# First columns split before the barrier, expert ends overlapped, normalising one group later

**Trace summary.** One profiled execution on the slowest core, in us unless ns is written; L12 is line 12 of the kernel. 1 busy time (PEld: TensorE's weight loads), 2 busy tenths in 40 slices (PEclk: granted clock), 3 DMA queues, 4 the chain that ended last, 5 costly groups with the idle time before them and its releaser, 6 DMA issues.

```text
span 1256.6 us, 26506 instructions
## 1 busy us (share of the span) xinstructions
PE 1143.3 (91%) x8368; PEld 1003.0 (80%) x8369; DVE 695.6 (55%) x2068; ACT 454.6 (36%) x774; POOL 789.8 (63%) x582
## 2 busy tenths in 40 slices
PE   6884899999999999829999999999999999897995
PEld 5664899999999999727777778888888888675774
DVE  5784777777777777727542222332323232386776
ACT  3785234333433343312221233333333333223232
POOL 6896987878787876100767954668645630375651
PEclk9997999999999999859999999999999999898998
DMA  8897456576657662851998567546545533567852
GB/s 279 285 292 211 108 147 194 166 214 183 196 163 212 181 195 91 277 203 50 344 371 293 215 219 245 190 163 222 195 158 197 171 108 109 184 177 249 267 171 67
DMA packets 111129, 250.22 MB, mean 199 GB/s; under 512 B 12385, under 2 KB 12385, under 8 KB 108497
## 3 DMA queue, kind: packets, MB, share of 16 engines
q1 hardware_dynamic: 98224, 187.48, 47.1%
q0 software_dynamic: 12832, 61.88, 14.3%
HBM read 152.94 MB, written 96.37 MB: 198 GB/s over the span
## 4 chain that ended last, share of the span: by engine, by line
PE 70%; POOL 10%; DVE 8%; issue 4%; DMA 4%; ACT 2%; SPq 1%; POOLq 0%; DVEq 0%; ACTq 0%
PE ps L803 26%; PE ps L693 19%; PE ps L748 7%; PE ps L707 6%; POOL o_g L1560 5%; PE ps L761 3%; PE ps L793 3%; PE ps L648 2%; POOL a_diag L1431 2%; POOL n_rstd L1442 2%; PE ps L680 2%; PE ps L785 1%; DMA x_columns<-c_nT 1%; DMA a_xT<-in_x_segments_columns 1%; DMA m_xTl<-x_columns 1%
## 5 line engine op out<-in xcount | busy, mean ns | idle before, releaser
L693 PE MATMUL ps<-c_kvh,c_gh 128*128 128x256 f32 (+1 forms) x640 | 200.8, 314 | 8.0 <-DVE c_za L1120 4.9
L803 PE MATMUL ps<-e_ws,e_xTh 128*128 x632 | 204.7, 405 | 3.2 <-DVE e_xTl L1090 2.3
L1476 POOL TENSOR_TENSOR c_kvl<-c_kv,c_kvh 128x2304 fp32r<-128x2304 f32 x31 | 160.2, 5167 | 60.9 <-ACT c_kvh L879 60.9
L748 PE MATMUL ps<-m_xTh,e_ws 128*128 128x512 f32 x512 | 165.1, 401 | 33.1 <-DVE m_xTl L1090 26.0
L693 PE MATMUL ps<-c_kvh,c_gl 128*128 128x256 f32 (+1 forms) x640 | 189.9, 297 | 0.0
L693 PE MATMUL ps<-c_kvl,c_gh 128*128 128x256 f32 (+1 forms) x640 | 189.7, 296 | 0.0
L1522 POOL TENSOR_TENSOR e_ws<-e_w,one 128x3072 fp32r<-128x3072 f32 x17 | 90.1, 5301 | 120.5 <-PE ps L803 118.5
L748 PEld LDWEIGHTS ps<-m_xTh,e_ws 128*128 128x128 f32 x512 | 99.2, 194 | 56.0 <-issue 26.7
L803 PEld LDWEIGHTS ps<-e_ws,e_xTh 128*128 128x128 f32 x632 | 113.7, 190 | 25.0 <-issue 4.2
L693 PEld LDWEIGHTS ps<-c_kvh,c_gh 128*128 128x128 f32 x640 | 121.7, 190 | 9.8 <-issue 4.1
L803 PE MATMUL ps<-e_ws,e_xTl 128*128 x316 | 125.2, 396 | 0.0
(11 more groups left out here) (168 smaller groups left out, 2388.9 us busy)
## 6 DMA issues: line engine op xcount, KB each, us to landing
e_w<-in_weights POOLq DMA_DIRECT2D x18, 1536.0 KB, 7.3
sorted_rows<-zeros SPq DMA_DIRECT2D x16, 1280.0 KB, 6.2
e_x<-sorted_rows SPq DMA_DIRECT2D x79, 256.0 KB, 2.8
sorted_results<-m_x SPq DMA_DIRECT2D x79, 256.0 KB, 2.1
c_kT<-in_ctx SPq DMA_DIRECT2D x32, 384.0 KB, 7.1
a_xT<-in_x_segments_columns SPq DMA_DIRECT2D x32, 256.0 KB, 4.5
a_x<-in_x_segments SPq DMA_DIRECT2D x32, 256.0 KB
x_reversed<-a_x SPq DMA_DIRECT2D x64, 128.0 KB, 3.6
```

The lines of the kernel that those rows point to most:

```text
L693: last = nc.tensor.matmul(acc, a[:, u % 4, g], b[:, u % 2, m, lo:hi], start=(n == 0), stop=(n == 3 * (NC - c) - 1))
L748: last = nc.tensor.matmul(ps[:, 4 + 2 * (j % 2) + w, :], a, b[:, :, c], start=(n == 0), stop=(n == 3 * NC - 1))
L803: last = nc.tensor.matmul(bank, a[:, c * P:(c + 1) * P], b, start=(n == 0), stop=(n == 3 * rows - 1))
L1476: nc.gpsimd.tensor_tensor(c_kvl[:, u % 2], c_kv[:, u % 2], c_kvh[:, u % 2].bitcast(F32), ALU.subtract).then_inc(c_kvld, 1)
```

**Starting point.**

| | before |
|---|---|
| time, median of 3 runs | 1257.91 us (1256.4 to 1260.71) |
| the profiled execution: time, span | 1258.15 us, 1256.6 us |
| TensorE (PE) busy, share of span | 1143.3 us, 91% |
| VectorE (DVE) busy | 695.6 us, 55% |
| ScalarE (ACT) busy | 454.6 us, 36% |
| GpSimd (POOL) busy | 789.8 us, 63% |
| chain that ended last | PE 70%, POOL 10%, DVE 8%, issue 4%, DMA 4% |

**Task.**

```python
x = _layernorm(x + dilated_attention(x))              # x: 16 x 256 x 512
x = _layernorm(x + long_convolution(ctx, ctx, x))     # 32 heads, by FFT
# feed-forward, flat = x as 4096 x 512 rows
logits = flat @ router_w.T                            # 16 experts
scores = softmax(logits)
_, topk_idx = top_k(logits + router_bias, 2)
topk_scores = take_along_axis(scores, topk_idx)       # normalised to sum 1
for e in range(16):
    h = silu(flat @ Wu[e]) * (flat @ Wg[e])           # 512 -> 256
    out = out + combine[:, e:e + 1] * (h @ Wd[e])     # 256 -> 512
out = out + silu(flat @ Su[0]) * (flat @ Sg[0]) @ Sd[0]   # shared expert, 512 -> 512
x = _layernorm(x + out)
```

**Patch.** The first group's columns are loaded into the second slot of m_x while the last heads of the convolution are still at work, and split ahead of the barrier; the rows of the second group, which were loaded there, are loaded behind it. The wait for the last stores of columns moves behind the barrier (c_xr moves behind c_n and c_nT in memory). The first sorted tile is transposed ahead of the last down product of the fourth group; the first columns of the last stage are split inside the last steps of the sorted tiles. In the last stage the normalising of a group is done between the silu steps of the next group, all splits of the next group's columns come at the head of the down products, and the orders of the adds, statistics, scales and gathers change with that.

```diff
@@ -98,7 +98,7 @@
         i = (k - 1) * PER + j
         return i if j < PER and i < EARLY else None
 
-    DIRECT = (0, BEFORE)
+    DIRECT = (BEFORE,)
 
     def late_tile(k, j):
         return (BEFORE + k - 1) * GT + j
@@ -110,9 +110,10 @@
     for k in range(1, AFTER + 1):
         for j in range(SC):
             gathered += [late_tile(k, j)] + ([early_tile(k, j)] if early_tile(k, j) is not None else [])
-        judged += early_tiles(k) + [late_tile(k, j) for j in range(GT)]
+        lt, et = [late_tile(k, j) for j in range(GT)], early_tiles(k)
+        judged += [lt[0], et[0], lt[1], et[1], lt[2], et[2], et[3], lt[3]]
         for j in range(GT):
-            finished += ([early_tile(k, j)] if early_tile(k, j) is not None else []) + [late_tile(k, j)]
+            finished += [early_tile(k, j), late_tile(k, j)]
     assert sorted(gathered) == sorted(finished) == list(range(NT))
 
     x_rows = x.rearrange("b n d -> (b n) d")
@@ -191,9 +192,9 @@
             return c_scope.enter_context(nc.sbuf_tensor(name, shape, dt))
 
         CR = 8
-        c_xr = sbc("c_xr", [P, CR, D])
         c_n = sbc("c_n", [P, 4, D])
         c_nT = sbc("c_nT", [P, 2, D])
+        c_xr = sbc("c_xr", [P, CR, D])
         c_qT = sbc("c_qT", [P, 2, NC, EXT * B])
         c_za = sbc("c_za", [P, NC, 3, W])
         c_zb = sbc("c_zb", [P, NC, ND - 2, W])
@@ -383,6 +384,16 @@
 
             return 4 + u % 2 if isinstance(h, int) and h >= H - 3 else 1
 
+        def first_columns(j):
+
+            return m_x[:, 1, j]
+
+        def columns_of(g, j):
+
+            if g == 0:
+                return first_columns(j).rearrange("p (c t) -> p c t", c=NC)
+            return m_xTl[:, j].bitcast(F32) if g in DIRECT else m_cols[:, j]
+
         def rows_of_head(dram_rows, h):
 
             return dram_rows.rearrange("(b h i) d -> h i b d", b=B, i=DH)[bass.ds(h, 1)].rearrange(
@@ -512,11 +523,15 @@
                 if i == 0:
                     for n in range(4):
                         sp.wait_ge(x_out[n], X2_OUT + 32)
+                    for n in range(2):
+                        sp.wait_ge(xT_in[n], XT_OUT + 32)
                     for n in range(AR):
                         sp.wait_ge(x_in[n], LAST_IN)
                 if i >= 0:
                     for t in range(2 * i, 2 * i + 2):
-                        load_tile(t)
+                        if t < GT:
+                            sp.dma_start(first_columns(t), x2T[t]).then_inc(xT_in[2], 16)
+                            load_tile(t)
                         stage(t)
 
             def store_columns(h, u, r):
@@ -524,14 +539,15 @@
                 sp.dma_start(x2T[bass.ds(h, 1)].rearrange("o p w -> (o p) w"), c_nT[:, u % 2]).then_inc(xT_in[u % 2], 16)
 
             pipelined(sp, H, CR, [(load_head, 0), (store_x2, 7), (store_columns, 7), (clear_sorted, 7), (load_first, 5)])
+            after_conv(sp)
             for u in range(2):
                 sp.wait_ge(xT_in[u], XT_LAST)
-            after_conv(sp)
             for u in range(4):
                 sp.wait_ge(x_out[u], X2_OUT + 16 * H // 4)
 
 
-            load_columns_of(0)
+            sp.wait_ge(m_xTld, GT)
+            load_group(1)
             load_columns_of(1)
             for g in range(2, BEFORE):
                 store_group(g - 2)
@@ -580,9 +596,10 @@
             for u in range(XR):
                 sp.wait_ge(e_sto[u], 16 * len(range(u, NX, XR)))
             load_group(BEFORE + 1)
+            load_columns_of(BEFORE + 1)
             for n, t in enumerate(finished):
                 if n % (2 * GT) == 0:
-                    k = n // (2 * GT) + 1
+                    k = n // (2 * GT) + 2
                     if BEFORE + k < GROUPS:
                         load_columns_of(BEFORE + k)
                 sp.wait_ge(o_ym, n + 1)
@@ -763,8 +780,18 @@
                         n += 1
                 last.then_inc(m_y, 1)
 
+            def sorted_T(t, u, r):
+                pe.wait_ge(e_xin[u], (r + 1) * 16)
+                wait(pe, e_xTld, t - 1)
+                for c in range(NC):
+                    last = nc.tensor.transpose(ps[:, u % 2, c * P:(c + 1) * P],
+                                               e_x[:, u, c * P:(c + 1) * P], ident[:])
+                last.then_inc(e_xT, 1)
+
             def group_down(g, at):
                 for j in range(GT):
+                    if g == BEFORE - 1 and j == GT - 1:
+                        sorted_T(0, 0, 0)
                     down(g, j, at)
 
             for g in range(BEFORE):
@@ -785,14 +812,6 @@
                     last = nc.tensor.transpose(ps[:, 4 + u % 2, c * P:(c + 1) * P],
                                                e_h[:, u % 2, c * P:(c + 1) * P], ident[:])
                 last.then_inc(e_hT, 1)
-
-            def sorted_T(t, u, r):
-                pe.wait_ge(e_xin[u], (r + 1) * 16)
-                wait(pe, e_xTld, t - 1)
-                for c in range(NC):
-                    last = nc.tensor.transpose(ps[:, u % 2, c * P:(c + 1) * P],
-                                               e_x[:, u, c * P:(c + 1) * P], ident[:])
-                last.then_inc(e_xT, 1)
 
             def product(bank, high, low, off, row0, rows):
                 n = 0
@@ -806,8 +825,8 @@
                 return last
 
             def sorted_up_gate(t, u, r):
-                if isinstance(t, int) and t == 0:
-                    pe.wait_ge(m_ad, EARLY)
+                if isinstance(t, int) and t < 2:
+                    pe.wait_ge(m_ad, EARLY - 1 + t)
                 ready = pe.value_load(r_wait[0:1, bass.ds(t, 1)], min_val=1, max_val=E)
                 off = pe.value_load(r_off[0:1, bass.ds(t, 1)], min_val=0, max_val=(WR - 1) * 2 * WS)
                 pe.wait_ge(e_wld, ready)
@@ -822,7 +841,11 @@
                 product(ps[:, 6 + u % 2, :], e_hTh[:, u % 2], e_hTl[:, u % 2], off, NC, FC).then_inc(e_yp, 1)
 
             pe.wait_ge(r_done, 1)
-            pipelined(pe, NX, XR, [(sorted_T, 0), (sorted_up_gate, 1), (hidden_T, 2), (sorted_down, 3)])
+            def later_T(t, u, r):
+                if not (isinstance(t, int) and t == 0):
+                    sorted_T(t, u, r)
+
+            pipelined(pe, NX, XR, [(later_T, 0), (sorted_up_gate, 1), (hidden_T, 2), (sorted_down, 3)])
 
 
             pe.wait_ge(e_yc, NX)
@@ -931,25 +954,26 @@
                     nc.scalar.activation(e_ws[:, at + 2 * WS + piece:at + 3 * WS], e_w[:, 1, piece:WS], ACT.Copy
                                          ).then_inc(m_wh, 1)
 
-            def high_ahead(h, u, r):
-
-                if isinstance(h, int) and h >= H - 3:
-                    shared_high(h - (H - 3))
-
-            pipelined(act, H, CR, [(but_first(kv_high), 1), (copy_logits, 7), (copy_x2T, 6), (copy_q, 1),
-                                   (c_normalise, 5), (but_first(squares), 0), (high_ahead, 5)])
-
-            after_conv(act)
-
             def tile_high(g, j):
                 act.wait_ge(xT_in[2 + g % 2], XT_OUT + (g // 2 + 1) * GT * 16)
                 wait(act, m_ug, g * SC)
-                cols = m_xTl[:, j].bitcast(F32) if g in DIRECT else m_cols[:, j]
-                nc.scalar.activation(m_xTh[:, j], cols, ACT.Copy).then_inc(m_xThd, 1)
+                nc.scalar.activation(m_xTh[:, j], columns_of(g, j), ACT.Copy).then_inc(m_xThd, 1)
 
             def group_high(g):
                 for j in range(GT):
                     tile_high(g, j)
+
+            def high_ahead(h, u, r):
+
+                if isinstance(h, int) and h >= H - 3:
+                    shared_high(h - (H - 3))
+                if isinstance(h, int) and h == H - 1:
+                    group_high(0)
+
+            pipelined(act, H, CR, [(but_first(kv_high), 1), (copy_logits, 7), (copy_x2T, 6), (copy_q, 1),
+                                   (c_normalise, 5), (but_first(squares), 0), (high_ahead, 5)])
+
+            after_conv(act)
 
             def silu(g, j):
                 act.wait_ge(m_ug, g * SC + (j + 1))
@@ -964,9 +988,10 @@
                 act.wait_ge(e_win[0], 16)
                 for u in range(4):
                     act.wait_ge(x_out[u], X2_OUT + 16 * H // 4)
+                for u in range(2):
+                    act.wait_ge(xT_in[u], XT_LAST)
                 nc.scalar.activation(e_ws[:, 0:WS], e_w[:, 0], ACT.Copy).then_inc(e_whd, 1)
 
-            group_high(0)
             act.wait_ge(r_sh, 1)
             nc.scalar.activation(r_q[:], r_q[:], ACT.Exp).then_inc(r_ex, 1)
             act.preload_act_table(ACT.Silu)
@@ -1008,7 +1033,12 @@
                 wait(act, e_sto[u], r * 16)
                 nc.scalar.activation(e_y[:, u], ps[:, 6 + u % 2, :], ACT.Copy).then_inc(e_yc, 1)
 
-            pipelined(act, NX, XR, [(sorted_high, 0), (sorted_silu, 1), (hidden_high, 2), (copy_result, 3)])
+            def columns_high(t, u, r):
+                if isinstance(t, int) and t >= NX - GT:
+                    tile_high(BEFORE, t - (NX - GT))
+
```

(128 more changed lines are left out.)

**Predicted.** Two places were taken to decide: the turn from convolution to shared expert, and TensorE's waits in the last stage. Savings of 21 + 14 + 4 + 2 = 41 us gave 1217 us, range 1204 to 1236.

**After the run.** The edit saved 2.7% of the run time.

The changed kernel took 1223.4 us (median of 4 runs, 1222.23 to 1224.76) against 1257.47 us: a ratio of 0.9725, 95% interval 0.9706 to 0.9744. The profiled execution's span is 1221.2 us against 1256.6 us, 35.4 us less.

| instant | before | after | earlier by |
|---|---|---|---|
| last transpose of the convolution | 519.4 | 520.0 | -0.7 |
| first shared product | 556.25 | 535.62 | 20.6 |
| first sorted product | 699.0 | 677.1 | 21.9 |
| end of the sorted tiles' products | 1082.5 | 1058.7 | 23.8 |
| first product of the last stage | 1086.44 | 1059.40 | 27.0 |

The account below looks back on a forecast made before the run.

Parts of the forecast that it names:

- The first turn: Convolution to shared expert: early column loads and splits start the first shared product near 535 us, 21 us less.
- The wait for the column stores: At the convolution's end: the barrier waits for column stores; moving this behind it is part of the 21 us.
- The turn to the sorted rows: At the start of the sorted tiles: the earlier first transpose of the sorted rows gives about 2 us.
- The last stage: Last stage: of TensorE's 21.2 us of waits 14 us go, and some 4 us of slow clock with them.
- The slow clock: Last stage: TensorE runs partly at the lower clock after idle time; some 4 us of that go.
- a rest that stays: Last stage: VectorE, 29.4 us busy in a group of 38, keeps the rest of the waits beyond 14 us.
- That normalising held the next silu, and so all the waits of the last stage: Last stage: ScalarE holds the next silu behind normalising, and that behind GpSimd's scales; TensorE waits 21.2 us in all.
- one later group for all four: Last stage: a group was taken as 38 us with 33.8 us of busy TensorE.
- The way to a slower end: Last stage's VectorE work bunched, gathers behind late scales, four groups each 5 us longer, first turn nothing: 1275 us; chance 0.03.

**Why the prediction was right, and where a term was off.**

Forecast were 1217 us, 41 us less, in a range of 1204 to 1236; measured were 1223.4 us, 34 us less. The main cause is the first turn, the way from the convolution to the shared expert: with the first columns loaded and split inside the convolution, the wait for the column stores moved behind the barrier, and all else as before, the kernel took 1238.4 us against 1257.9, 19.5 of the 34 us. Another 7.0 us are the trailing of the normalising by a group: with that alone put back the changed kernel took 1230.4 us. The rest, about 7.5 us, is left by difference, if the parts simply add up; the earlier splits at both ends of the sorted tiles and the new orders on VectorE and GpSimd were not run alone.

- **The first turn, forecast 21 us: right.** TensorE's first shared product moved from 556.25 to 535.62 us. What sets it now is the copy of the last head's columns (to 533.4 us), its logits and the barrier. That everything behind moves with it held too: with this part alone the first sorted product came 20.4 us earlier, the last stage's first product 20.2, the end 19.9.
- **The wait for the column stores, counted as a part of it: worth little, and nothing that shows in the time.** With the wait back ahead of the barrier the changed kernel took 1223.7 us. From the convolution's last transpose to the first shared product 36.9 us passed before, 17.9 with the wait put back and 15.6 in the changed kernel. So 19.0 of these 21.3 us come with the early columns: their load (11.15 us, with the split behind it) leaves the chain, and the last store lands in 4.07 us (7.85 before). The moved wait is worth 2.3 us at that point; at the end of the span 0.5 us of it were left, in a profiled execution whose convolution had ended 1.0 us earlier.
- **The turn to the sorted rows, forecast 2 us: somewhat low.** From the first shared product to the end of the sorted tiles TensorE gained 3.2 us. A wait of 2.3 us ahead of the first sorted product went, one of 0.7 us for the rows themselves came, and the granted clock over the first 101 us of sorted tiles is 1.00 where it was 0.98.
- **The last stage, forecast 18 us (14 of waits, 4 of slow clock): this step failed in its size.** Its start and four groups gave 14.2 us, and the tail behind the last product grew from 11.1 to 13.7 us, so 11.6 were left. The waits of TensorE that the forecast counted did go: at the stage's first product 3.9 to 0.7 us, for the hidden products 7.1 to 0.6, for their low parts 9.8 to 3.1, together 16.4 us. The slow clock gave more than forecast: the granted clock rose from 0.92 to 0.96 in the groups to 1.00, and TensorE's busy time over the four fell from 141.7 to 134.5 us, by 7.2 us. But the wait for VectorE's add of the shared result grew from 0.4 to 9.9 us, so about 7 us of the 14 were left. The forecast took VectorE's load as a rest that stays; it did not ask what in the new order stands ahead of that add. Four splits (2.5 us) and two expert adds (1.5 us) stand there, though TensorE needs none of them before the next group. With VectorE adding the shared result first in each down product, and the same work, the kernel took 1215.7 us, and that wait 3.1 us. These 7.7 us are about the 6.4 us by which the forecast was missed. What lengthened the tail no run shows: VectorE's last add starts 2.8 us behind the last product (0.1 before), but with the add put first the tail was 14.7 us.
- **That normalising held the next silu, and so all the waits of the last stage: right, but at one boundary only.** With normalising put back into its own group TensorE waited once for the hidden products, 6.7 us, at the first boundary between groups; GpSimd makes its gathers there one behind the other from the start of the stage, about 1.25 us apart, and the scales come behind them. The Trainium skill (GPSIMD Engine Reference, Key points) says that indirect DMAs can be issued from GpSimd only. The trace agrees as far as it goes: all 64 gathers of the changed kernel's last stage stand on GpSimd, 1001 ns each in the mean. The wait for the low parts did not come back (3.0 us in that run, 9.8 before), so its going does not hang on the place of the normalising, and with the first turn alone it was still 9.6 us. Before, VectorE spent 5.2 us on each round of a hidden product in the third group without a gap, four expert adds and a statistic among it; the change takes the statistics out of these rounds. That this is what took the wait away is likely and not shown, as it was not run alone. The forecast had also taken one later group for all four; the groups before took 37.1, 44.6, 39.0 and 38.3 us.
- **The way to a slower end** (VectorE's adds, splits and statistics bunched in the down products, gathers behind late scales, each group 5 us longer, the first turn worth nothing: 1275 us, where these terms make 1276 to 1278). The bunching came true as 9.9 us of waiting, but the four groups became 11.0 us shorter together, and at the first turn no transfer stands in the chain any more.

The Trainium skill (Perfetto Trace Analysis, Optimization Strategy) says that a gap which repeats can mean too few buffers for the next tile. The trace agrees in part: TensorE's waits of 1.5 to 2.1 and of 1.2 us come back in three groups, and are for a PSUM bank to be emptied; but with the same two banks another order on VectorE took away 6.8 of 9.9 us.

**What to carry to other kernels.**

At a barrier between stages, follow the first transfer of the next stage back: if its data is ready long before, load and prepare it inside the old stage, into memory that the old stage does not use; here that was 19.5 us, of which the wait moved behind the barrier beside it accounts for some 2 us at the most. When work moves between phases of an engine that takes its instructions in the order of the program, list what then stands ahead of the instruction that frees a buffer for the busiest engine, and put that instruction first; here VectorE's order alone was worth 7.7 us. Read every period of a repeated stage: one group of four did not stand for the others (37.1, 44.6, 39.0 and 38.3 us).

**What the hardware showed that I had not expected.**

One 256 KB store, the last of the convolution's columns, landed in 7.85 us before and in 4.07 us once the first columns were loaded earlier and the wait for it stood ahead of the barrier as before; what in the traffic made the difference no run shows.

Waits of up to 2.1 us between down products left the granted clock at 1.00 in every group of the changed kernel. Before, with waits of 3.6 to 6.8 us in the stage, the groups' granted clock was 0.92 to 0.96: behind the wait of 6.8 us it was 0.50 from 1142 to 1146 us and 1.00 again from 1147, and a pair of matmuls took 1.05 us at the lower level and 0.62 at the higher.
